# Mixing: a mask in bf16 and other orders of silus, splits and gated rows; experts: the short tile's high and low rows as one set of columns

**Trace summary.** One profiled execution on the slowest core, in us unless ns is written; L12 is line 12 of the kernel. 1 busy time (PEld: TensorE's weight loads), 2 busy tenths in 40 slices (PEclk: granted clock), 3 DMA queues, 4 the chain that ended last, 5 costly groups with the idle time before them and its releaser, 6 DMA issues.

```text
span 149.2 us, 2908 instructions
## 1 busy us (share of the span) xinstructions
PE 140.2 (94%) x972; PEld 128.1 (86%) x972; DVE 112.1 (75%) x304; ACT 96.9 (65%) x232; POOL 36.1 (24%) x72
## 2 busy tenths in 40 slices
PE   7999999998779979998989998999999999999991
PEld 2889889887679968997977897899999999999990
DVE  0056997997795577679947779999887777797763
ACT  3035886899766969196158959747969494949400
POOL 7442496297038619110020030000000000000000
PEclk9999999999999999999999999999999999999999
DMA  4999940000000000000000307396160604100012
GB/s 133 384 407 405 399 180 0 2 2 7 0 0 0 0 4 0 0 0 0 0 7 0 106 30 296 94 271 197 49 185 4 185 2 131 54 0 0 4 47 72
DMA packets 6029, 13.63 MB, mean 91 GB/s; under 512 B 672, under 2 KB 1784, under 8 KB 6016
## 3 DMA queue, kind: packets, MB, share of 16 engines
q1 hardware_dynamic: 6016, 13.47, 26.6%
HBM read 13.00 MB, written 0.46 MB: 90 GB/s over the span
## 4 chain that ended last, share of the span: by engine, by line
PE 67%; DVE 18%; ACT 7%; issue 3%; DMA 2%; POOL 1%; DVEq 0%; ACTq 0%
PE bank L1500 15%; PE bank L1262 8%; PE bank L1501 7%; PE bank L1302 5%; PE bank L1306 4%; PE bank L1303 4%; PE bank L1304 4%; PE bank L1305 4%; PE bank L1333 3%; DMA pt<-in_patches_a 2%; DVE hid_l L1059 2%; PE bank L1274 2%; DVE hid L1129 2%; ACT hid L719 1%; PE bank L1471 1%
## 5 line engine op out<-in xcount | busy, mean ns | idle before, releaser
L1500 PE MATMUL bank<-e,hid_h 128*128 128x384 f32 (+1 forms) x120 | 34.7, 357 | 0.1
L719 ACT ACTIVATE hid<-bank,w_e 128x256 f32<-128x256 f32 (+1 forms) x48 | 23.4, 501 | 11.3 <-PE bank L1306 10.0
L1501 PE MATMUL bank<-e,hid_l 128*128 128x192 f32 (+1 forms) x120 | 30.1, 251 | 0.0
L757 ACT CAST hid_h<-hid 128x256 fp32r<-128x256 f32 (+1 forms) x48 | 19.6, 431 | 6.6 <-DVE hid L1129 6.6
L1500 PEld LDWEIGHTS bank<-e,hid_h 128*128 128x128 f32 (+1 forms) x120 | 21.2, 177 | 1.5 <-DVE hid_l L1137 0.4
L1137 DVE TENSOR_TENSOR hid_l<-hid,hid_h 128x256 fp32r<-128x256 f32 (+1 forms) x48 | 21.1, 451 | 0.7 <-ACT hid_h L757 0.6
L1501 PEld LDWEIGHTS bank<-e,hid_l 128*128 128x128 f32 (+1 forms) x120 | 21.5, 180 | 0.0
L1129 DVE TENSOR_TENSOR hid<-hid,pt 128x256 f32<-128x256 f32 (+1 forms) x36 | 16.0, 454 | 7.3 <-ACT hid L719 7.2
L1302 PE MATMUL bank<-xa_h,e_h 128*128 128x256 f32 (+1 forms) x48 | 14.9, 311 | 0.4 <-ACT hid L719 0.4
L1303 PE MATMUL bank<-xa_l,e_h 128*128 128x256 f32 (+1 forms) x48 | 14.2, 296 | 0.0
L1305 PE MATMUL bank<-xc,e_h 128*128 128x256 f32 (+1 forms) x48 | 14.2, 295 | 0.0
(11 more groups left out here) (235 smaller groups left out, 348.2 us busy)
## 6 DMA issues: line engine op xcount, KB each, us to landing
w_e<-in_first SPq DMA_DIRECT2D x8, 385.5 KB, 4.7
w_e<-in_second SPq DMA_DIRECT2D x8, 288.0 KB, 2.9
pt<-gate_rows SPq DMA_DIRECT2D x6, 288.0 KB, 4.7
pt<-in_patches_a SPq DMA_DIRECT2D x3, 448.0 KB, 4.3
pt<-in_patches_b SPq DMA_DIRECT2D x2, 480.0 KB, 6.5
w_m<-in_mlp SPq DMA_DIRECT2D x1, 768.0 KB, 10.6
w_in<-in_in_x SPq DMA_DIRECT2D x1, 642.0 KB, 8.1
w_m<-in_mlp SPq DMA_DIRECT2D x1, 576.0 KB, 9.2
```

The costliest lines, as they stand in the source:

```text
L719: a.activation(hid[:, chunk, t0:t0 + m], bk[:, 0:m], ACT.Gelu, bias=bias)\
L757: a.copy(hid_h[:, s * HC + c, t0:t0 + m], hid[:, s * HC + c, t0:t0 + m]).then_inc(hid_hi, 1)
L1500: mm(both, hid_h[:, chunk0 + c, t0:t0 + m], pair, start=start and c == 0, stop=False)
L1501: ins = mm(high, hid_l[:, chunk0 + c, t0:t0 + m], w[:, c, 0, :], start=False, stop=stop and c == chunks - 1)
```

**Starting point.**

| | before |
|---|---|
| median of 3 runs | 150.2 us (150.17 to 150.3) |
| profiled execution | 150.89 us, its span 149.2 us |
| busy share: PE, PEld, DVE, ACT, POOL | 94%, 86%, 75%, 65%, 24% |
| chain that ended last, by engine | PE 67%, DVE 18%, ACT 7%, issue 3%, DMA 2% |
| busy us from 24 to 44.5 us: PE, DVE, ACT, POOL | 18.30, 18.03, 17.17, 9.17 of 20.50 |
| busy us from 97 to 146.1 us: PE, DVE, ACT, POOL | 49.01, 39.72, 31.91, 0.00 of 49.10 |

**Reference program.**

```python
h = patches @ conv_w + conv_b + pos_emb                      # (576, 192)
u = rmsnorm(layernorm(h)) ; z, xBC, dt = split(u @ in_proj_W)
xs, B, C = split(silu(causal_conv4(xBC)))                    # 384 + 128 + 128
dt = softplus(dt + dt_bias)
y = scan(xs, dt, -exp(A_log), B, C) + xs * D                 # along the 36 tokens of an image
y = rmsnorm(y * silu(z), ssm_norm_w) @ out_proj_W
res = layernorm(h) + y
h = h + gelu(rmsnorm(res) @ mlp_W1) @ mlp_W2                 # 192 -> 768 -> 192
x = layernorm(h) ; top2, idx = top_k(x @ Wg, 2) ; p = softmax(top2)
y[e] = gelu(x @ W1[e] + b1[e]) @ W2[e] + b2[e]               # 8 experts, 192 -> 384 -> 192
out = h + sum_k p[k] * y[idx[k]]
```

**Patch.** In the mixing, the scan's mask and the unit matrix that brings it into PSUM become bf16. ScalarE's scaled and rounded output weights (`out_h`) move from behind the silus to the stretch before the step size's exponentials; the gate's first two silus move behind those of the convolution, the third behind the first copy of a turned group, and the first four of the six gate products get a bank each, so that only the last two follow a silu of the gate. VectorE's low parts of the output weights come in one row; the low parts of the MLP's first weights move from VectorE to GpSimd and those of its second weights from GpSimd to VectorE. VectorE gates two groups and then splits two, where it gated one and split one in turn. In the MLP and the experts, the low rows of the short tile lie right behind its high rows in one buffer and are made by an instruction of their own for all chunks; in experts from the second on, high and low rows of the short tile (64 and 64) are the weights of one matmul against the pair of W2, in place of two matmuls. The low rows' product so lands on the upper 64 partitions of the bank, and one more addition brings it in at the end.

```diff
 HALVES = [(0, 2 * P), (2 * P, T - 2 * P)]
+SHORT = TILES[-1][1]
...
         G = [bank[3], bank[0]]
-        GATE_BANK = [bank[4], bank[2]]
+        GATE_BANK = [bank[4], bank[2], bank[5], bank[6], bank[4], bank[2]]
         XT = [bank[1], bank[3], bank[0], bank[7]]
...
         ones = sb("ones", [P, 1])
-        past = sb("past", [GROUP, GROUP])
+        past = sb("past", [GROUP, GROUP], BF16)
+        ident_mask = sb("ident_mask", [GROUP, GROUP], BF16)
         after_a = sb("after_a", [GROUP, GROUP])
...
         yz2 = w_in[:, :, :].rearrange("p a n -> p (a n)")[:, 0:IC * T].rearrange("p (c t) -> p c t", c=IC)
-        hid_h = sb("hid_h", [P, FC, T], F32R)
-        hid_l = sb("hid_l", [P, FC, T], F32R)
+        hid_parts = sb("hid_parts", [P, FC, 2 * T], F32R)
+        hid_h, last_l, hid_l = hid_parts[:, :, 0:T], hid_parts[:, :, T:T + SHORT], hid_parts[:, :, T + SHORT:2 * T]
+        last_both = hid_parts[:, :, T - SHORT:T + SHORT]
         yz_h = hid_h[:, 0:IC, :]
-        yz_l = hid_l[:, 0:IC, :]
+        yz_l = hid_parts[:, IC:2 * IC, 0:T]
...
             pool.wait_ge(consts, 6)
+            g.tensor_scalar(ident_mask[:, :], ident[0:GROUP, 0:GROUP], 1.0, 0.0, ALU.mult, ALU.add)\
+                .then_inc(mask_ready, 1)
             g.tensor_scalar(past[:, :], upto[:, :], -HIDDEN_PAST, HIDDEN_PAST, ALU.mult, ALU.add)\
-                .then_inc(skip_ready, 1)
+                .then_inc(mask_ready, 1)
...
             pool_taps(POOLED_ITEMS[1])
-            pool.wait_ge(m2_hi, 1)
-            g.tensor_tensor(m2[:, :, 1, :], w_m2[:, :, :], m2[:, :, 0, :].bitcast(F32), ALU.subtract)\
-                .then_inc(m2_lo, 1)
             for n, (t0, m) in enumerate(GROUPS):
...
                     .then_inc(mix_done, 1)
+            for j in range(2):
+                pool.wait_ge(m1_hi, j + 1)
+                g.tensor_tensor(m1_l[:, j, :], w_m1[:, j, :], m1_h[:, j, :].bitcast(F32), ALU.subtract)\
+                    .then_inc(m1_lo, 1)
...
                 act.wait_ge(proj_done, len(CONV_ITEMS) + n + 1)
-                a.activation(zs[:, j, t0:t0 + m], GATE_BANK[n % 2][:, 0:m], ACT.Silu).then_inc(z_used, 1)
+                a.activation(zs[:, j, t0:t0 + m], GATE_BANK[n][:, 0:m], ACT.Silu).then_inc(z_used, 1)
...
+            def out_high(c):
+                a.activation(out_h[:, c, :], w_out[:, c, :], ACT.Copy,
+                             scale=vec[:, V_SSM + c:V_SSM + c + 1]).then_inc(out_hi, 1)
             turn_high(0)
...
             turn_high(1)
+            act.wait_ge(ld_out, 16)
+            out_high(0)
+            out_high(1)
             take_diagonal()
...
             take_conv(5)
+            out_high(2)
             act.wait_ge(dt_in, 2)
...
             silu(C_, proj_used, 5)
-            take_gate(0)
-            take_gate(1)
             silu(X0, proj_used, 6)
...
             silu(X0 + 2, pool_conv, 2)
-            take_gate(2)
-            act.wait_ge(ld_out, 16)
-            for c in range(IC):
-                a.activation(out_h[:, c, :], w_out[:, c, :], ACT.Copy,
-                             scale=vec[:, V_SSM + c:V_SSM + c + 1]).then_inc(out_hi, 1)
+            take_gate(0)
+            take_gate(1)
             for n in range(0, NG, 2):
...
                 a.copy(xt[0:m, n, :], XT[n % 4][0:m, 0:INNER]).then_inc(xt_even, 1)
+                if n == 0:
+                    take_gate(2)
                 take_gate(3 + n // 2)
...
-            def output_parts(n):
+            def output_high(n):
...
                 a.copy(yz_h[:, :, t0:t0 + m], yz[:, :, t0:t0 + m]).then_inc(yz_hi, 1)
+            def output_square(n):
+                t0, m = GROUPS[n]
                 a.activation(yz2[:, :, t0:t0 + m], yz[:, :, t0:t0 + m], ACT.Square).then_inc(yz_sq, 1)
+            def output_parts(n):
+                output_high(n)
+                output_square(n)
...
-            for n in range(4):
+            for n in range(2):
+                output_high(n)
+            for n in range(2):
+                output_square(n)
+            for n in range(2, 4):
                 output_parts(n)
...
-            def mlp1_low(j):
-                dve.wait_ge(m1_hi, j + 1)
-                v.tensor_tensor(m1_l[:, j, :], w_m1[:, j, :], m1_h[:, j, :].bitcast(F32), ALU.subtract)\
-                    .then_inc(m1_lo, 1)
             def out_low(c):
...
+            for c in range(IC):
+                out_low(c)
             for n in range(1, NG, 2):
                 m = GROUPS[n][1]
-                out_low(n // 2)
-                if n < 4:
-                    mlp1_low(n // 2)
                 dve.wait_ge(xt_done, n + 1)
                 v.tensor_copy(xt[0:m, n, :], XT[n % 4][0:m, 0:INNER]).then_inc(xt_odd, 1)
+                if n == 1:
+                    dve.wait_ge(m2_hi, 1)
+                    v.tensor_tensor(m2[:, :, 1, :], w_m2[:, :, :], m2[:, :, 0, :].bitcast(F32), ALU.subtract)\
+                        .then_inc(m2_lo, 1)
             def residual(k):
...
-            for n in range(NG + 1):
-                if n == NG - 2:
-                    dve.wait_ge(ss3_sum, 1)
-                    v.tensor_scalar(ss3[:, 0:2], SUMS[0][:, 0:2], 1.0 / INNER, EPS, ALU.mult, ALU.add)\
-                        .then_inc(ss3_base, 1)
-                if n == NG - 1:
-                    residual(0)
-                    residual(1)
-                if n < NG:
-                    t0, m = GROUPS[n]
-                    dve.wait_ge(z_used, IC if t0 + m <= EARLY else len(GATE_ITEMS))
-                    dve.wait_ge(y_done, n + 1)
-                    src = work(n)[:, 0:IC * m].rearrange("p (c t) -> p c t", c=IC)
-                    v.tensor_tensor(yz[:, :, t0:t0 + m], src, zs[:, :, t0:t0 + m], ALU.mult)\
-                        .then_inc(yz_done, 1)
-                if 1 <= n <= NG:
-                    t0, m = GROUPS[n - 1]
-                    dve.wait_ge(yz_hi, n)
-                    v.tensor_tensor(yz_l[:, :, t0:t0 + m], yz[:, :, t0:t0 + m],
-                                    yz_h[:, :, t0:t0 + m].bitcast(F32), ALU.subtract).then_inc(yz_lo, 1)
+            def scan_output(n):
+                t0, m = GROUPS[n]
+                dve.wait_ge(z_used, IC if t0 + m <= EARLY else len(GATE_ITEMS))
+                dve.wait_ge(y_done, n + 1)
+                src = work(n)[:, 0:IC * m].rearrange("p (c t) -> p c t", c=IC)
+                v.tensor_tensor(yz[:, :, t0:t0 + m], src, zs[:, :, t0:t0 + m], ALU.mult)\
+                    .then_inc(yz_done, 1)
+            def scan_low(n):
+                t0, m = GROUPS[n]
+                dve.wait_ge(yz_hi, n + 1)
+                v.tensor_tensor(yz_l[:, :, t0:t0 + m], yz[:, :, t0:t0 + m],
+                                yz_h[:, :, t0:t0 + m].bitcast(F32), ALU.subtract).then_inc(yz_lo, 1)
+            scan_output(0)
+            scan_output(1)
+            scan_low(0)
+            scan_low(1)
+            scan_output(2)
+            scan_output(3)
+            scan_low(2)
+            scan_low(3)
+            dve.wait_ge(ss3_sum, 1)
+            v.tensor_scalar(ss3[:, 0:2], SUMS[0][:, 0:2], 1.0 / INNER, EPS, ALU.mult, ALU.add)\
+                .then_inc(ss3_base, 1)
+            scan_output(4)
+            scan_low(4)
+            residual(0)
+            residual(1)
+            scan_output(5)
+            scan_low(5)
             mlp_rows(0)
...
                 t0, m = HALVES[h]
+                m = 2 * P
                 dve.wait_ge(mlp_hi, n + 1)
...
                                 hid_h[:, c, t0:t0 + m].bitcast(F32), ALU.subtract).then_inc(hid_split, 1)
+            def split_last(chunk0, chunks):
+                c = slice(chunk0, chunk0 + chunks)
+                v.tensor_tensor(last_l[:, c, :], hid[:, c, T - SHORT:T], hid_h[:, c, T - SHORT:T].bitcast(F32),
+                                ALU.subtract).then_inc(last_split, 1)
...
             split_hidden(FC + 5)
+            split_last(0, FC)
             low1(1, w1_at(1))
...
                 t0, m = HALVES[h]
+                m = 2 * P
                 dve.wait_ge(hid_hi, before + (j + 1))
...
                     .then_inc(hid_split, 1)
+                if j == UPS - 1:
+                    split_last(s * HC, HC)
...
                 dve.wait_ge(sum_half, k + 1)
+                if k == NT - 1:
+                    link(v.tensor_tensor(acc[0:m, k, :], TILE_BANK[k][m:2 * m, 0:D], acc[0:m, k, :], ALU.add))
                 v.tensor_tensor(acc[0:m, k, :], TILE_BANK[k][0:m, D:2 * D], acc[0:m, k, :], ALU.add)\
...
                     pe.wait_ge(exp_done, 1 if n == 0 else 3)
+                elif n < 4:
+                    pe.wait_ge(proj_used, n + 3)
                 else:
-                    pe.wait_ge(z_used, n - 1)
-                product192(GATE_BANK[n % 2][:, 0:m], in_h, in_l, PROJ_X + P * j, P, t0, m).then_inc(proj_done, 1)
+                    pe.wait_ge(z_used, n - 3)
+                product192(GATE_BANK[n][:, 0:m], in_h, in_l, PROJ_X + P * j, P, t0, m).then_inc(proj_done, 1)
...
```

(39 more changed lines are left out.)

**Effect.** New time over old: 0.9875, so faster.

The changed kernel takes 148.4 us (median of 4 runs, 148.22 to 148.62), the kernel before 150.25 us beside it: a ratio of 0.9875, with a 95% interval of 0.9857 to 0.9893. That is 1.85 us faster, just outside the range, and about half of the 3.5 us forecast. The profiled execution took 148.41 us with a span of 146.7 us.

A forecast was written before the change was run, and what follows sets the result against it. It took a chain through TensorE, ScalarE and VectorE to bound the mixing, and TensorE's matmul columns from the experts on. Sum: 150.2 - 2.2 (output projection) - 1.7 (packing) + 0.4 (third addition) = 146.7 us, range 145.5 to 148.3.

The forecast's parts named there:

- the turned groups 1.2 us sooner by the silus and the bf16 mask: Mixing: gate silus put behind the transposes and a shorter TensorE step before the exponentials bring the transposes 1.2 us sooner.
- VectorE's mixing products end where they did: Mixing: VectorE's mixing products end at the same time as before the change.
- The other half of the step: Mixing: the transposes still wait for VectorE's mixing products.
- the output projection 2.2 us sooner: End of the mixing: all the mixing edits together bring the output projection 2.2 us sooner.
- the same chain follows: Behind the output projection: the same chain as before follows, so the 2.2 us stay in the sum.
- the short tile's own split costs VectorE what the shorter splits save: Short tile's rows: their split in an own instruction costs VectorE about what the shorter other splits save; not in the sum.
- 21 packed chunks at 0.08 us: Experts: three chunks in seven experts, each one matmul at an estimated 0.18 us for 0.17 and 0.09, save 1.7 us.
- 0.4 us for the third addition: End: the last tile gets a third addition, like its last one of 0.35 us, plus 0.4 us with its wait.
- The way to a slower kernel that the forecast named: ScalarE's earlier work delays VectorE's products over a microsecond, extra splits cost each expert 0.4 us; about 151 us, slower 0.05.

**Why the kernel became faster, and by half of what was forecast.**

The kernel became 1.85 us faster (150.25 to 148.4 us) for two reasons of about equal size. With the experts' short tile multiplied in two matmuls again it took 149.3 to 149.7 us at full clock, where 148.6 us is the estimate for the changed kernel, so packing is worth about 0.9 us; with the exchange of low parts between GpSimd and VectorE undone it took 149.3 and 149.7 us, so the exchange is worth as much. That is about the whole of the 1.85 us: what the other edits won was, by subtraction, given back behind the mixing, most of it by two new choices on VectorE. With both undone (the first two residual sums ahead of the fifth group's split again, and no instruction of its own for the short tile in the MLP) the kernel took 147.5 to 147.9 us. The forecast of 146.7 us had carried the mixing's lead to the end undiminished.

- **The forecast had the turned groups 1.2 us sooner by the silus and the bf16 mask.** They came 1.12 us sooner, counted from the start of the scan's mask on TensorE (7.06 us behind it for 8.18), and just as soon (7.06 us) with the exchange undone, so this lead is not the exchange's. The step holds; the silus and the mask were not tried apart.
- **It said that VectorE's mixing products end where they did.** This failed, to the kernel's good: they started 1.24 us sooner. Before, GpSimd's subtraction of 1,152 columns (31.32 to 33.98 us) held up one of VectorE's normalised rows for 2.71 us instead of 0.37. The change took that subtraction from GpSimd, and the rows were done in 2.03 us instead of 4.38. With the exchange undone, the 2.72 us row was back and the products started as late as before (7.35 us behind the mask for 7.34). The other half of the step, that the turned groups wait for these products, held: with the exchange undone the second turned group waited 0.88 us for them. The row's length stood in the trace of before: the five rows took 4.38 us together, with 0.37 as their median.
- **It had the output projection 2.2 us sooner.** It came 2.06 us sooner, but as the sum of two errors, so the near match is luck: the gated rows were 2.62 us sooner, and then the first split of them took 1.15 us instead of 0.5, because GpSimd's new subtractions (36.67 to 40.84 us) held it up. With one of them moved to VectorE the split took 0.5 us, and VectorE's own subtraction was held up instead (1.66 us for 0.96).
- **It said that the same chain follows.** This is the step that failed most: 0.71 us of the lead was gone at the MLP's first product. At TensorE's square sums, which go into the norm of the gated rows, GpSimd's additions of the squares had been done just in time (at 46.52 us, and TensorE was there at 46.56); TensorE, sooner by 2 us, now waited 0.3 and 0.4 us for GpSimd there. The second wait comes from the new order on VectorE: the fifth group's split, which itself waits 0.53 us for ScalarE, stands ahead of the residual sums on which GpSimd's next power (the reciprocal root for a norm) and, behind it, its last additions hang. With the sums first, the second wait was gone and the kernel took 147.9 to 148.1 us. What would take the first wait away was not tried.
- **It said that the short tile's own split costs VectorE what the shorter splits save, and so put it at nothing in the sum.** By busy time that is about so. In the MLP the shorter splits only wait for ScalarE's high parts, while the own instruction (0.47 us) lies in VectorE's unbroken chain to the next normalisation. It cost 0.41 us in the trace; with the low rows made 320 columns at a time the kernel took 148.0 us.
- **It counted 21 packed chunks at 0.08 us, 1.7 us in all, and 0.4 us for the third addition.** The price was right: a packed chunk takes 0.18 us, and experts 2 to 6 are 0.27 us shorter each, 1.37 us together. Mis-sized was the number of experts: ahead of expert 3's first product, behind expert 1, TensorE waits for VectorE's split of the next weights, 0.51 us instead of 0.25 when unpacked, so its saving is lost. The last expert's saving falls into VectorE's sums; together with the third addition (0.37 us) the end grew by 0.26 us.

In sum: 2.06 - 0.71 - 0.41 - 0.06 + 1.37 - 0.26 = 1.99 us from the mask to the last sum in the two traces, for 1.85 by the medians; the 0.06 is expert 1 and its neighbourhood. Of the 1.51 us that these traces lack to the forecast 3.5 us, 1.12 are the two steps behind the mixing (0.71 and 0.41), 0.25 the experts and the end, and 0.14 the output projection. The way to a slower kernel that the forecast named did not come: VectorE's products started sooner, and no packed matmul is among TensorE's waits of 0.2 us and more.

The Trainium skill, page SBUF — State Buffer, section SBUF: two separate sides, says that VectorE and GpSimd share a pair of ports as an exclusive lock: beside a GpSimd instruction that reads SBUF, a VectorE instruction with two inputs in SBUF, or one in a two-port mode, blocks fully if it starts later, and holds GpSimd up if it starts first. The traces agree: VectorE's 0.37 us row (31.40 us) took 2.71 us and ended 0.13 us behind GpSimd's instruction (whether it ran in a two-port mode no trace shows), the 0.5 us split with two inputs in SBUF took 1.15 us, and the gating with one operand in PSUM took 0.50 us beside the same subtraction, as it did alone.

Open: what the silus' order, the mask and the gating by twos are worth each at the end, and what the blocked split alone costs at the end, since the run that freed it blocked another instruction.

**What to carry to other kernels.**

A lead is worth only what the next engine's order lets through: after speeding up one stage, look at which off-path engine had been done just in time (here GpSimd at the square sums, VectorE ahead of expert 3) and read its next wait, before adding the lead to the end. An instruction that is moved between VectorE and GpSimd changes not only two queues, but also which instructions of the other engine are held up while it runs; in the trace that shows as a maximum far from the median of the same tile. A saving of busy time counts only where the engine is not waiting, and a cost always counts in an unbroken chain: the shorter splits and the extra one were about equal in busy time, and 0.4 us apart in effect.

**What the runs showed of the hardware.**

VectorE's copies out of PSUM and its gating with one operand in PSUM ran at their usual 0.5 us beside GpSimd's subtraction, while a subtraction of two operands in SBUF and a normalisation with one such operand were held up. The blocking goes both ways: in the run with half of the subtraction on VectorE, GpSimd's half took 2.39 us from 36.73 us on, during VectorE's long subtraction (36.08 to 37.42 us); of the 4.17 us for both halves in the changed kernel that leaves an estimated 1.78 us for the second, which started behind it.

The granted clock can fall around the output projection and the MLP's start (between 44 and 60 us in the traces where it fell). Windows of the kernel with the short tile in two matmuls again (stretch, its length, busy us and instructions of PE, PEld, DVE, ACT and POOL, granted clock, DMA):

```profile
41.00:44.00 3.00, 1.88 (x17) 1.73 (x17) 2.70 (x6) 2.08 (x6) 2.34 (x6) 1.00 0.00 0
...
50.00:53.00 3.00, 2.11 (x18) 1.92 (x19) 1.85 (x7) 1.62 (x4) 0.86 (x1) 0.94 0.00 0
53.00:56.00 3.00, 3.00 (x16) 3.00 (x15) 1.77 (x5) 2.25 (x10) 1.41 (x3) 0.50 0.03 5
```

From 53 to 56 us the clock was at its lower level (1.2 of 2.4 GHz); TensorE had been busy 1.88 of 3 us from 41 to 44 us and 2.11 from 50 to 53. The changed kernel with 2.02 and 2.12 there, and the one with the residual sums first and no own split in the MLP with 1.96 and 2.12, kept 1.00; the kernel before, with 2.66 and 3.00, kept it too. So these stretches by themselves do not decide it, and what does was not tried. It matters, since a fall costs more than the change gains: with the residual sums first the kernel took 147.9 to 148.1 us at full clock and 151.2 to 153.1 us in executions with a mean granted clock of 0.951 to 0.966. The changed kernel kept 0.994 or more in its four executions, but was not run beside the experiments.
